# A gated cross-attention and expert block on one core: a new opening, and three small jobs moved at the change from projections to attention

### What does this kernel compute?

```python
x = x + tanh(g_xattn[0]) * attention(layernorm(x), ctx, ctx, Wq, bq, Wk, bk, Wv, bv, Wo, bo)
x = x + tanh(g_ffn[0]) * experts(layernorm(x), router_w, w1, b1, w2, b2)

def attention(query, key, value, ...):          # 16 heads of 16 columns
    Q, K, V = query @ Wq + bq, key @ Wk + bk, value @ Wv + bv
    attn = softmax(Q K^T / 4)                   # per head
    return (attn V) @ Wo + bo

def experts(x, ...):
    scores = softmax(x @ router_w.T)            # 8 experts
    gate_vals, sel_idx = top_k(scores over the tokens, 33)
    h = gelu(x[sel_idx] @ w1[e] + b1[e])
    out[sel_idx] += (h @ w2[e] + b2[e]) * gate_vals
```

### What was edited?

- The opening: TensorE first runs 20 products of 128 columns on constants as soon as these exist, then turns the normalized `x` and behind it the context of the first pair (the other way round before), then runs 4 more such products. ScalarE and VectorE take `x` ahead of the context, `project` waits for the remainder of `x` before Q and for that of the context only before K, and the turn of the biases moves between Q and K.
- The transfers: `x` comes in four pieces and not three, and the context of pairs 2 and 3 is issued by SP ahead of and behind the other early loads, and not by ScalarE in its first iteration.
- The change to attention: the last two maxima of batch 0 go ahead of K's remainder and `low_max` ahead of V's; the gates' tanh moves into the last iteration of the first stage.
- The output bias moves to the end of step 1 (its cast is folded into a second addition), the router's rows are centred at the start of step 2 and turned at its end, and the split of `Wo` moves behind step 1. The stacks of batch 3 are loaded ahead of the last store.

```diff
@@ -310,7 +310,7 @@
     dve_step, pool_step = sem("dve_step"), sem("pool_step")
     passed = sem("passed")
-    x_landed = [sem(f"x_landed{r}") for r in range(3)]
+    x_landed = [sem(f"x_landed{r}") for r in range(4)]
     c_landed = [sem(f"c_landed{r}") for r in range(2)]
...
     tx_done, tc_done = sem("tx_done"), sem("tc_done")
@@ -450,7 +450,9 @@
         load_w(2, Wv)
...
         load_ctx(sp, 0, 1)
-        load_x(2, 4, NB)
+        load_x(2, 4, 8)
+        load_ctx(sp, 1, 0)
+        load_x(3, 8, NB)
         load_w(3, Wo)
...
         sp.dma_start(const_rows[NE * MH:NCONST, :], b2.rearrange("e (k p) -> (e k) p", p=P)).then_inc(small_landed, 16)
@@ -473,6 +475,7 @@
             sp.dma_start(vring[n][:].rearrange("p c h w -> p (c h w)"),
...
+        load_ctx(sp, 1, 1)
         store(0, 0)
...
         store(1, 0)
@@ -490,8 +493,8 @@
             sp.wait_ge(ready, 2)
...
         load_stacks(sp, 0, 2)
+        load_stacks(sp, 0, 3)
         store(3, 1)
-        load_stacks(sp, 0, 3)
         load_values(0, 1)
         def stage_b(i):
@@ -625,8 +628,6 @@
         low_v(NP // 2 - 1, 1)
-        low_w(3, wo_lo_ready)
...
         def stage_b(i):
...
                 b, r = 4 * i + u, u % 2
@@ -635,6 +636,8 @@
                     heads = slice(GH * g, GH * g + GH)
...
                                        ALU.subtract).then_inc(plo_ready, 1)
+                if is_known(b) and b == 1:
+                    low_w(3, wo_lo_ready)
...
@@ -754,18 +757,18 @@
         act.activation(table_of[:, 0:1], eps[:], ACT.Sqrt)
...
         ln_root(0, 0)
+        high_in(0, 0, 0)
         high_w(1)
         high_in(0, 0, 1)
-        high_in(0, 0, 0)
+        high_w(2)
         ln_root(0, 1)
-        high_w(2)
         act.wait_ge(bias_ready, 1)
...
             for r in range(2):
-                if not last:
+                if not last and not (is_known(i) and i == 0):
                     load_ctx(act, i + 1, r)
...
                     high_in(i + r, 1 - r, 1)
@@ -775,11 +778,14 @@
                 high_qk(i, r, 0)
...
                 high_qk(i, r, 1)
+                if last and r:
+                    act.wait_ge(small_landed, 16 * 6)
+                    act.activation(tg[:], gates[:], ACT.Tanh).then_inc(gates_ready, 1)
                 high_v(i, r)
                 middle_qk(i, r, 0)
+                if last and r:
+                    row_max(0, 0)
                 middle_qk(i, r, 1)
...
-        rounds(act, NP // 2, stage_a, tail=1)
...
             b = 4 * i + u
@@ -787,6 +793,8 @@
                 act.wait_ge(mt_done, b + 1)
...
                 act.activation(mrow[u % 2][0:NH, :], ps[0:NH, 6, 0:P], ACT.Copy).then_inc(mhi_ready, 1)
...
+        rounds(act, NP // 2, stage_a, tail=1)
...
             b = 4 * i + u
@@ -833,12 +841,10 @@
         def stage_b(i):
...
                 step_b(i, u)
...
-        row_max(0, 0)
+                if is_known(i) and i == 0 and u == 1:
+                    high_w(3)
...
         middle_v(NP // 2 - 1, 1)
-        act.wait_ge(small_landed, 16 * 6)
-        act.activation(tg[:], gates[:], ACT.Tanh).then_inc(gates_ready, 1)
-        high_w(3)
         rounds(act, NB // 4, stage_b, tail=1)
@@ -1019,7 +1025,7 @@
         def stats_in(i, r):
...
-            dve.wait_ge(x_landed[min(p, 2) if is_known(p) else 2], 16)
+            dve.wait_ge(x_landed[(0, 1, 2, 2)[p] if is_known(p) and p < 4 else 3], 16)
             rows = rows_in(i, r)
...
             return step.mark(dve.bn_stats(stats[:, 1, :], rows[1]))
@@ -1086,11 +1092,11 @@
         dve.tensor_tensor(by_dim_out(w_lo[0][:]), by_dim(wraw[:, 0]), by_dim_out(f32(w_hi[0][:])), ALU.subtract).then_inc(wq_lo_ready, 1)
+        low_in(0, 0, 0)
         dve.wait_ge(bias_landed, 16 * 3)
...
         low_in(0, 0, 1)
-        low_in(0, 0, 0)
         whole_norm(0, 1)
...
         dve.tensor_copy(bias_t[:, 0:2 * KD], ps[:, 7, 0:2 * KD])
@@ -1117,13 +1123,11 @@
                 rest_qk(i, r, 0)
...
                     maxima(0, 0, 2)
+                    maxima(0, 0, 3)
                 rest_qk(i, r, 1)
                 if last and r:
-                    maxima(0, 0, 3)
+                    low_max(0, 0)
                 rest_v(i, r)
...
-        step.rounds(NP // 2, stage_a, 4, tail=1)
...
             b = 4 * i + u
@@ -1131,6 +1135,9 @@
                 dve.wait_ge(mhi_ready, b + 1)
...
                                   ALU.subtract).then_inc(mrow_ready, 1)
...
+        step.rounds(NP // 2, stage_a, 4, tail=1)
...
             return ps[:, 2 + c, 0:NH // 2 * VW].rearrange("p (h w) -> p h w", w=VW)
@@ -1183,21 +1190,26 @@
             for b in range(first, last):
...
-        dve.wait_ge(small_landed, 16 * 6)
-        step.then_wait(dve.tensor_reduce(router_mean[:, 0:1], router_rows[:], AX, ALU.add))
-        step.then_wait(dve.tensor_scalar(router_mean[:, 1:2], router_mean[:, 0:1], 1.0 / D, None, ALU.mult))
-        dve.tensor_scalar(router_rows[:], router_rows[:], router_mean[:, 1:2], None, ALU.subtract).then_inc(router_ready, 1)
-        low_max(0, 0)
         maxima(0, 1, 0)
...
-        dve.wait_ge(bv_done, 1)
-        step.then_wait(dve.tensor_tensor(bo_all[:], ps[:, 7, D:2 * D], bo_all[:], ALU.add))
-        step.then_wait(dve.tensor_copy(bo_parts[:], bo_all[:]))
-        dve.tensor_tensor(bo_parts[P // 2:, :], bo_all[P // 2:, :], f32(bo_parts[P // 2:, :]), ALU.subtract).then_inc(bo_ready, 1)
+        def whole_bias():
...
+            dve.wait_ge(bv_done, 1)
+            dve.wait_ge(small_landed, 16 * 6)
+            step.mark(dve.tensor_tensor(bo_parts[:], ps[:, 7, D:2 * D], bo_all[:], ALU.add))
+            step.then_wait(dve.tensor_tensor(bo_all[:], ps[:, 7, D:2 * D], bo_all[:], ALU.add))
+            dve.tensor_tensor(bo_parts[P // 2:, :], bo_all[P // 2:, :], f32(bo_parts[P // 2:, :]), ALU.subtract).then_inc(bo_ready, 1)
...
+        def router_centred():
+            step.then_wait(dve.tensor_reduce(router_mean[:, 0:1], router_rows[:], AX, ALU.add))
+            step.then_wait(dve.tensor_scalar(router_mean[:, 1:2], router_mean[:, 0:1], 1.0 / D, None, ALU.mult))
+            dve.tensor_scalar(router_rows[:], router_rows[:], router_mean[:, 1:2], None, ALU.subtract).then_inc(router_ready, 1)
...
             further, ahead, back, before, out_, routed = (shift(i, u, k) for k in (2, 1, -1, -2, -3, -4))
+            if is_known(i) and i == 0 and u == 2:
+                router_centred()
             inverse_o(*before, 1)
...
             maxima(*ahead, 2)
@@ -1212,7 +1224,9 @@
             maxima(*further, 0)
...
             maxima(*further, 1)
-            if is_known(i) and i == 0 and u == 0:
+            if is_known(i) and i == 0 and u == 1:
+                whole_bias()
+            if is_known(i) and i == 0 and u == 2:
                 dve.wait_ge(gates_ready, 1)
...
                 dve.tensor_copy(const_t[:], ps[:, 4, 0:NCONST + KD * NE]).then_inc(const_ready, 1)
@@ -1422,9 +1436,9 @@
             return ins
-        def turn_in(i, r):
+        def turn_in(i, r, which=slice(0, 2)):
             p = 2 * i + r
-            for bank, src, low, done in ((1, cin, clo_ready, tc_done), (0, xn, xlo_ready, tx_done)):
+            for bank, src, low, done in ((1, cin, clo_ready, tc_done), (0, xn, xlo_ready, tx_done))[which]:
                 if bank:
...
                 else:
@@ -1438,10 +1452,9 @@
             p = 2 * i + r
-            pe.wait_ge(xlo_ready, p + 1)
-            pe.wait_ge(clo_ready, p + 1)
             first = is_known(i) and p == 0
             for n, hi, lo, bank, free, done in ((0, xt_hi, xt_lo, 2, qrest_ready, q_done), (1, ct_hi, ct_lo, 3, krest_ready, k_done)):
+                pe.wait_ge((xlo_ready, clo_ready)[n], p + 1)
                 need(pe, free, p)
...
                     pe.wait_ge((wq_lo_ready, wk_lo_ready)[n], 1)
@@ -1450,6 +1463,8 @@
                         ins = product([ps[:, bank, m * PT:m * PT + PT]], w_hi[n][:, k, m * P:m * P + P],
...
                 ins.then_inc(done, 1)
+                if first and n == 0:
+                    turn_bias()
             need(pe, vrest_ready, p)
...
                 pe.wait_ge(wv_lo_ready, 1)
@@ -1465,11 +1480,17 @@
                 pe.matmul(ps[:, bank, 0:columns], ident_b[:], head_row[:, 0:columns // P, :], start=True, stop=True)
         pe.wait_ge(ident_ready, 1)
-        turn_in(0, 0)
...
-        pe.wait_ge(bias_sorted, 1)
-        pe.transpose(ps[:, 7, 0:3 * KD], bias_rows[:, 1, :], ident[0:3 * KD, 0:3 * KD])
-        pe.transpose(ps[:, 7, 3 * KD:6 * KD], bias_rows[:, 0, :], ident[0:3 * KD, 0:3 * KD]).then_inc(bias_tr, 1)
+        pe.wait_ge(head_ready, 1)
+        idle_products(20, 5, P)
+        turn_in(0, 0, slice(1, 2))
+        turn_in(0, 0, slice(0, 1))
+        idle_products(4, 5, P)
...
+        def turn_bias():
+            pe.wait_ge(bias_sorted, 1)
+            pe.transpose(ps[:, 7, 0:3 * KD], bias_rows[:, 1, :], ident[0:3 * KD, 0:3 * KD])
```

(1 more changed line is left out.)

### Where does the old version spend its time?

The page is one execution under the profiler, slowest core; times in us unless marked ns, Lnnn a source line. Parts: engine busy times, 40 slices in busy tenths (PEclk is TensorE's granted clock), DMA queues, the critical chain, the costliest instruction groups (busy, mean ns, idle before and its releaser), DMA issues.

```text
span 409.2 us, 10917 instructions
## 1 busy us (share of the span) xinstructions
PE 376.3 (92%) x3755; PEld 358.7 (88%) x3755; DVE 305.2 (75%) x690; ACT 259.0 (63%) x477; POOL 182.0 (44%) x164
## 2 busy tenths in 40 slices
PE   2889986899999998879999999999999999999996
PEld 2789975888888987458899999999999999999996
DVE  7699987899889888686946739194774919379586
ACT  4388976988888888988525436252544525152595
POOL 3256676877877877667450210405040140500054
PEclk9999997999999999779999999999999999999999
DMA  7547999666757580102048530504233050300023
GB/s 231 171 139 227 266 262 267 162 168 185 195 159 199 148 286 27 41 6 72 32 147 169 206 105 8 198 0 121 84 103 103 13 192 0 103 1 2 2 91 115
DMA packets 44083, 51.19 MB, mean 125 GB/s; under 512 B 3638, under 2 KB 37908, under 8 KB 44052
## 3 DMA queue, kind: packets, MB, share of 16 engines
q1 hardware_dynamic: 42420, 49.22, 40.7%
q10 hardware_dynamic: 1632, 1.57, 1.3%
HBM read 36.95 MB, written 8.45 MB: 111 GB/s over the span
## 4 chain that ended last, share of the span: by engine, by line
PE 72%; DVE 13%; ACT 5%; issue 4%; DMA 2%; POOL 1%; SPq 0%; DVEq 0%; ACTq 0%
PE ps L1417 18%; PE ps L1419 18%; PE ps L1421 18%; DVE mneg L1078 5%; PE ps L1487 3%; PE ps L1689 2%; PE ps L1773 2%; PE ps L1679 2%; PE ps L1525 1%; PE ps L1526 1%; PE ps L1588 1%; DMA cin<-in_ctx_dram 1%; PE ps L1436 1%; ACT p L810 1%; DVE o L1156 1%
## 5 line engine op out<-in xcount | busy, mean ns | idle before, releaser
L661 POOL TENSOR_TENSOR w_lo<-w1raw,w_hi 128x2048 fp32r<-128x2048 f32 x7 | 36.4, 5202 | 119.4 <-ACT w_hi L891 119.4
L636 POOL TENSOR_TENSOR p_lo<-p,p_hi 128x512 f16<-128x512 f32 x64 | 74.5, 1172 | 21.8 <-ACT p_hi L818 21.5
L948 ACT ACTIVATE h<-ps,const_t 128x528 f32<-128x528 f32 x64 | 44.8, 700 | 39.6 <-PE ps L1421 35.4
L1417 PE MATMUL ps<-xs_hi,w_hi 128*128 128x264 f32 x256 | 52.6, 284 | 1.3 <-ACT h L948 1.0
L1417 PE MATMUL ps<-h_hi,w_hi 128*128 128x264 f32 x256 | 53.0, 288 | 0.0
L1419 PE MATMUL ps<-xs_lo,w_hi 128*128 128x264 f32 x256 | 52.5, 284 | 0.0
L1421 PE MATMUL ps<-xs_hi,w_lo 128*128 128x264 f32 x256 | 52.5, 283 | 0.0
L896 ACT ACTIVATE w_hi<-w2raw 128x2048 fp32r<-128x2048 f32 x8 | 15.4, 1920 | 58.4 <-PE ps L1421 58.4
L1421 PE MATMUL ps<-h_hi,w_lo 128*128 128x264 f32 x256 | 52.1, 285 | 0.0
L1419 PE MATMUL ps<-h_lo,w_hi 128*128 128x264 f32 x256 | 52.1, 285 | 0.0
L1385 DVE TENSOR_SCALAR xsel<-ps,const_t 128x528 f32 (+1 forms) x16 | 12.3, 768 | 48.2 <-PE ps L1421 48.1
(11 more groups left out here) (202 smaller groups left out, 1035.3 us busy)
## 6 DMA issues: line engine op xcount, KB each, us to landing
w1raw<-in_L_ffn_w_dram SPq DMA_DIRECT2D x8, 1024.0 KB, 4.8
w2raw<-in_L_ffn_w_dram SPq DMA_DIRECT2D x8, 1024.0 KB, 5.4
vring<-vparts SPq DMA_DIRECT2D x8, 400.0 KB, 3.6
qk_scratch<-qparts SPq DMA_DIRECT2D x16, 192.0 KB, 2.5
qk_scratch<-kparts SPq DMA_DIRECT2D x16, 192.0 KB, 2.5
qst<-qk_scratch SPq DMA_DIRECT2D x16, 192.0 KB, 3.0
kst<-qk_scratch SPq DMA_DIRECT2D x16, 192.0 KB, 3.4
hot_t<-rank_rows SPq DMA_DIRECT2D x8, 264.0 KB
```

The source lines that it names most:

```text
L636: pool.tensor_tensor(p_lo[r][:, heads, :], p32[:, g], p_hi[r][:, heads, :], ALU.subtract).then_inc(plo_ready, 1)
L661: pool.tensor_tensor(w1_lo[:], w1raw[:], f32(w1_hi[:]), ALU.subtract).then_inc(w1lo_ready, W1_PIECES)
L948: act.activation(h32[m % 2][:], ps[:, 2 * (m % 2):2 * (m % 2) + 2, 0:HALF], ACT.Gelu, bias=b1_col(e, m)).then_inc(gelu_done, 1)
L1417: pe.matmul(outs[j], hi, rhs_hi[j], start=first, stop=False)
```

### How long did it take before?

| | |
|---|---|
| time before, median of 3 runs | 410.69 us (410.22 to 410.87) |
| the profiled execution's own time | 411.09 us |
| its span in the profile | 409.2 us |
| TensorE busy, matmuls | 376.3 us, 92% of the span |
| VectorE busy | 305.2 us, 75% |
| ScalarE busy | 259.0 us, 63% |
| GpSimd busy | 182.0 us, 44% |
| first product of a projection | at 9.69 us |
| last product of the projections | at 57.64 us |

### What happened to the run time?

Change in run time: +0.57%.

The kernel became slower: 413.24 us median of 10 runs (411.47 to 414.04), against 410.51 us of 10 runs of the kernel before; the ratio is 1.0057 with a 95% interval of 1.0039 to 1.0075, and the medians stand 2.73 us apart. The profiled execution took 413.37 us with a span of 411.6 us.

What follows compares the result with a forecast made beforehand. The prediction took TensorE to bound the projections and VectorE to be nearly full soon after steps 1 and 2 begin. Gains of 3.4 us (start) and 2.2 us (transition) summed to 5.6 us, giving 405.1 us, range 402.0 to 408.4 us.

Steps and rivals of the forecast that it cites:

- The opening: Start of the kernel: constant products raise TensorE's clock level earlier and waits for the context go, about 3.4 us saved.
- the wait of 1.4 us for the context: Projections: TensorE's 1.4 us wait for the context of pair 3 goes, as that context is loaded earlier.
- 0.5 us was put down: Start of the kernel: the first product no longer waits for the context's remainder, an estimated 0.5 us.
- Both costs should mostly go: Change to attention: TensorE's 3.1 us wait behind the bias and the slow products after it mostly go, about 4.5 us.
- 2.3 us given back: Attention steps 1 and 2: bias and router's rows return on a nearly full VectorE, costing 2.3 us of the transition's gain.
- the sum: Whole kernel: 3.4 us at the start plus 2.2 us at the change to attention, 5.6 us saved.
- The other side: Steps 1 to 4: VectorE gives back its savings, stacks land late, TensorE's early level stays low; 412 us, slower 0.06.
- the early level of TensorE: First pair's products: the higher clock level comes about halfway, some 14 of 27 products save 0.105 us each, 1.5 us.

### Why was the prediction wrong?

The main cause of the slower kernel is where the output bias and the router's rows went on VectorE: from ahead of step 0, where TensorE in the changed kernel had to wait for the stacks of batch 2 in any case, to the border of steps 1 and 2, where nothing else held TensorE. With only these two jobs put back, the changed kernel took 407.22 us and not 413.24: 6.02 us by the medians, some 5.1 us by the ratios to the kernel before (0.9933 and 1.0057), either way more than the whole loss of 2.73 us. The parts add up to the outcome: the opening alone gave 2.0 us, the rest of the change with the two jobs put back another 1.3 us (408.52 to 407.22 us, with intervals that overlap), and the new place of the two jobs cost 6.0 us.

- **The opening was put at 3.4 us; it gave 2.0.** The step was right in kind and too large. Alone, on the kernel before, it took 408.52 us against 410.55. In the trace of the changed kernel the first pair's products reached the higher clock level partway (those of Q stand 0.21 us apart and those of K and V 0.12 us), and the wait of 1.4 us for the context went; the first product started only 0.26 us earlier (9.43 and not 9.69 us), where 0.5 us was put down. And between the first two pairs TensorE still waited 1.15 us for the context's remainder and 0.72 us for `x`, and then ran at a granted 0.83 and 0.86 from 15.6 to 27 us, where the kernel before shows 1.00: 12 products at 0.21 us and not 0.12 took back an estimated 1.1 us.

- **"Both costs should mostly go", the wait ahead of step 1 and the slow clock behind it: this is the step that failed first.** The prediction counted 4.5 us for taking VectorE's bias away from that place. It took the chain's word that the bias set the end of that wait, and did not ask what came next. The scores of batch 2 need stacks that in the changed kernel landed only at about 64.9 us; with the bias gone TensorE waited 2.32 us for them, with transfers at a share of 1.0 to 1.1, and then ran at a granted 0.50 from 64 to 70 us. From the turn of batch 0's maxima to that of batch 2's the changed kernel took 12.42 us, and with the bias and the router put back 12.67 us. Without that work anywhere in the steps the kernel took 408.19 us, no less than with it ahead of step 0. So nearly nothing was to be won there. The prediction also misread the clock of that place: the 0.74 that it took for the speed behind the wait is a mean over 64 to 70 us, and the wait itself lies in that stretch. In the kernel before, the products behind the wait ran at 0.50 (the line has busy times of PE, weight loads, DVE, ACT, POOL, then PEclk, DMA share, GB/s):

```profile
67.80:72.30 4.50, 4.48 (x40) 4.27 (x41) 2.36 (x5) 2.94 (x6) 2.31 (x2) 0.50 1.00 247
```


- **"2.3 us given back" in steps 1 and 2: measured 5 to 6 us, and this decided the sign.** That VectorE's work would cost something in its new place was foreseen, its size was not, and the sum has no term for a slow clock behind it. The two jobs stand together, 2.9 us from 73.07 to 75.99, ahead of the maxima of batch 3; VectorE is busy through the rest of the wait, and TensorE idles.

```profile
75.20:79.00 3.80, 0.00 (x0) 0.00 (x0) 3.77 (x9) 1.26 (x3) 2.96 (x3) 0.77 0.29 66
79.00:86.70 7.70, 7.65 (x86) 7.38 (x87) 5.70 (x15) 4.69 (x9) 3.45 (x3) 0.50 0.61 156
```

  These are busy times of the changed kernel (PE, weight loads, DVE, ACT, POOL, PEclk, DMA share, GB/s). No product runs for 3.8 us, VectorE works 3.77 of them, and for the next 7.70 us TensorE is granted 0.50, the lower of its levels, 1.2 GHz. With TensorE kept busy by 16 useless products through that gap, the maxima came just as late (79.01 against 79.05 us), the clock stayed at 1.00, the next turn of maxima came 5.16 us later and not 7.67, and the kernel took 410.09 us: of what the new place cost, 2.5 us by the turns and 3.15 us by the medians were the clock, and the rest is put down to the delay. The Trainium skill, "TensorE: Matmul & The Clock Gate", section "Terms", reckons the penalty of throttled time as that time times one minus the rate that was let through; by that page 7.70 us at half the rate would cost an estimated 3.85 us. Both measured figures, 2.5 and 3.15 us, are below that; that not every part of a step waits for TensorE's products is a likely reason, and is not shown.

- **The other side was named and held too unlikely.** The prediction said that a full VectorE could give back all that it saved and that late stacks under saturated transfers could come with it, at 412 us, and gave slower a chance of 0.06. Both happened. It also made the early level of TensorE a condition of that case, which was not needed: the level rose early, and the kernel was slower all the same. What it lacked was the link at the new place: the idle spell on TensorE was paid twice, once as the wait and once as slow products behind it. The prediction counted slow products behind the wait that it removed and none behind the wait that it made, although the kernel before had shown them, at 0.50 from 67.80 to 72.30 us.

- What stays open: which of the two jobs cost more, as they were always moved together, and how much a kernel in which no stack comes late would gain. The stacks of batch 2 loaded ahead of the first values gave 412.31 us, but then those of batch 3 came 3.0 us late.

### What carries over to other kernels?

Before you count a wait on the chain as a gain, look for what would end it next: here a transfer landed 2.3 us into the gap that the removed work had filled, so the work was nearly free where it stood. Work that is moved goes under a wait that stays; put as one block ahead of what TensorE needs, it cost here its length and then the clock. Cutting it up among several steps was not tried. Where a gap on TensorE can't be avoided, filling it with products that compute nothing was worth 2.5 to 3.15 us here.

### What did the runs show of the hardware that was not expected?

- The level of TensorE in the opening differs from one execution to the next, with the same code in the opening. In the changed kernel the first pair's products of Q stand 0.21 us apart; with the opening alone nearly all of that pair's products stand 0.12 us apart. In the kernel with the gap filled the same opening was granted 1.00 from 15.6 to 27 us, in the changed kernel 0.83 and 0.86. Over the profiled executions that share the opening and the early maxima, the first turn of maxima came between 57.09 and 58.72 us, so single runs tell gains under some 1.5 us there badly.
- The granted-clock column reads 1.00 from 9.70 to 15.60 us, although the products of Q ran 0.21 us apart there, the lower level. The Trainium skill, "TensorE: Matmul & The Clock Gate", Part 1, warns that the trace events of the clock gate have been seen to be unreliable on trn2, and this trace agrees. The spacing of the products is the safer reading here.
- One scaling of the head outputs on VectorE (L1163) took 1.25 us at 77.05 us in the changed kernel, inside the gap, against 0.29 us at 70.78; GpSimd worked alongside it both times. With the bias and the router put back it took 1.22 us too (at 75.22 us), but there it stood behind the maxima of its step, and TensorE waited 0.17 us for them. So about 1 us of the gap is the lengthening of this operation; what slowed it wasn't tested.
